# Interaction tower: x of the first two tiles by on-chip transposes, two landing buffers, and banks that rotate without restart

## The chip, the cores and the metric

One core of one Trainium2 chip. Five engines run their own instruction streams and meet at semaphores: TensorE (PE; its weight loads are listed as PEld), VectorE (DVE), ScalarE (ACT), GpSimd (POOL) and SyncE (SP), which here only issues DMAs. The metric is the device time of one execution in microseconds; the time given for a kernel is the median of its runs.

## The reference

Ids pick one row of 32 numbers from each of 32 tables, for 1024 examples. Two compressed interaction layers (128 features each) and a small dense tower follow:

```python
e = jnp.stack([tbl_f[ids[:, f]] for f in range(32)], axis=1)     # 1024 x 32 fields x 32 d

def _cin_forward(inputs, filters):                                # filters: 32*32 -> 128, 32*128 -> 128
    x0 = inputs; prev = inputs; outs = []
    for W in filters:
        z = jnp.einsum('bhd,bmd->bhmd', x0, prev)
        b, h, m, d = z.shape
        cur = jax.nn.relu(jnp.einsum('bpd,pn->bnd', z.reshape(b, h * m, d), W[0]))
        prev = cur; outs.append(cur)
    return jnp.sum(jnp.concatenate(outs, axis=1), axis=-1)

h = jnp.concatenate([cin, dense_ctx], axis=1)                     # 256 + 16
h = relu(h @ W_top1 + b_top1); h = relu(h @ W_top2 + b_top2); y = h @ W_top3
```

## The kernel before

The batch is cut into 8 blocks of 128 examples, and a block into 8 **tiles** of 4 values of d, so there are 64 tiles of 4 x 128 = 512 columns (`TPB` = 8, `DG` = 4, `C` = 512).

**A block's x.** GpSimd gathers the 32 fields of a block into `landing` (examples on partitions) with one indirect DMA a field (line 295). TensorE turns them with 8 transposes (line 702, into `a_bank[2]` and `l1_bank`), ScalarE copies them out to `x_t` (`turn_out`, line 370), and SP writes them to DRAM as `x_rows` (`write_x_rows`, line 237: 8 DMAs, 32 fields and 16 of them again, so that a roll by any number of fields is a plain window). For each tile SP then loads five arrays `xb` of 128 x 512 from `x_rows` (`load`, lines 251 and 253): array 0 holds the 32 fields four times, array c the fields rolled by 4c-3 to 4c. There are two sets of `xb`, by the tile's parity. ScalarE also copies a block's landing to `e_ring` with d ahead of the field (`keep_scalars`, line 379) and each tile's part of that to `x_now` (`copy_x`, line 391): the per-example scalars of layer 2.

**Layer 1 of a tile.** ScalarE copies array 0 to the PSUM bank `x_bank` (`base`, line 399), VectorE multiplies it by the four rolled arrays (`products`, line 536, giving `z`), ScalarE squares (`square`, lines 405 and 408), VectorE takes the low part of the square (`stack_low`, line 542). TensorE does four fp32 matmuls, which the trace lists as two halves each (line 714), and one small one (line 717) into `l1_bank`. ScalarE writes the relu as `p_hi` (line 385), VectorE the rest as `p_lo` (line 548) and a running sum (line 557).

**Layer 2 of a tile** is 16 steps, the **groups** `at` = 0 to 15: column group j = at // 4, a quarter of the fields each. A group is three matmuls into one of three `a_bank`s and three into one of three `d_bank`s (lines 726 to 728); then ScalarE scales the four 128-column parts of the a bank by the examples' scalars into `scaled` (line 418), and VectorE does the same with the d bank and adds (`mixed`, line 610). GpSimd adds four groups to one with three adds (line 303), and after the fourth column group folds the sums with two more.

The order on each engine is written out by hand: the small jobs of layer 1 for the tiles t+1 and t+2 stand behind fixed groups of tile t (`Z_AT` 1, 2, 4, 5; `SQUARE_AT` 6, 7; `STACK_AT` 9; `P_AT`, `P_LO_AT` 10; `SUM1_AT` 12; TensorE's layer 1 of tile t+1 behind groups 1, 3, 5, 7 and 8).

**Which bank a group gets** is worked out for a pair of tiles, and the pairs start anew: 32 groups are not a multiple of three banks.

```python
        def bank(par, at, banks):
            n = PAIRS * par + at
            return n % banks, next(d for d in range(1, 2 * PAIRS) if (n - d) % (2 * PAIRS) % banks == n % banks)
...
                    which, before = bank(par, at, D_BANKS)
                    wait(pe, d_added, PAIRS * t + at + 1 - before)
```

So the first two groups of an even tile write banks that were used two groups ago, not three. The 8 transposes of the next block stand in the first odd tile of a block, behind its last group, and the gathers of a block are spread over 26 column groups of the block before.

Of the kernel before, what the change touches and what calls it, by code (L numbers as in the profile page):

```python
# [29 lines left out]
N = 128  # L30
P = 128
# [9 lines left out]
D_BANKS, A_BANKS = 3, 3  # L41
PAIRS = DG * HALF

BASE_AT, Z_AT, SQUARE_AT, STACK_AT = 0, (1, 2, 4, 5), (6, 7), 9
X_AT, P_AT, P_LO_AT, SUM1_AT, SUM2_AT, KEEP_AT = 5, 10, 11, 12, 13, 14
L1_AT = (0, 1, 0, 1, 0, 1, 0, 1, 1)
POOL_OPS = 3 * DG + 2
AHEAD_FROM = 2
# [7 lines left out]
HALF_B = 512  # L56

def build_cin_tower(nc, dense_t, ids, tables, w0_pairs, w0_swapped, w0_last, w1, wt1, bt1, wt2, bt2, wt3, out):
    ctx = ExitStack()  # L60
    with ctx:
# [6 lines left out]

# [8 lines left out]
        ids_now = sb("ids_now", [P, F], I32)  # L77
        landing = sb("landing", [P, F, D])
# [7 lines left out]
        x_now = sb("x_now", [P, 2, DG, F])  # L86
# [4 lines left out]
        a_fold = sb("a_fold", [P, DG, 2 * N])  # L91
# [35 lines left out]
        wt1_sb = landing[:, :, :].rearrange(flat).rearrange("p (k n) -> p k n", n=H1)  # L127
# [4 lines left out]
        d_bank = [ctx.enter_context(nc.psum_tensor(f"d_bank{i}", [P, HG, N], F32)) for i in range(D_BANKS)]  # L132
        a_bank = [ctx.enter_context(nc.psum_tensor(f"a_bank{i}", [P, HG, N], F32)) for i in range(A_BANKS)]
# [3 lines left out]
        turn_banks = (a_bank[2][:, :, :].rearrange(flat), l1_bank[:, :])  # L137
# [6 lines left out]
        gathered = sem("gathered")  # L144
# [4 lines left out]
        ids_moved = sem("ids_moved")  # L149
# [3 lines left out]
        w1_ready = sem("w1_ready")  # L153
        turned = sem("turned")
        turned_out = sem("turned_out")
        e_ready = sem("e_ready")
        x_ready = sem("x_ready")
# [26 lines left out]
        def there(t):  # L184

            return not isinstance(t, int) or t < T

        def wait(eng, semaphore, value):

            if not isinstance(value, int) or value > 0:  # L190
                eng.wait_ge(semaphore, value)

        def bank(par, at, banks):

            n = PAIRS * par + at
            return n % banks, next(d for d in range(1, 2 * PAIRS) if (n - d) % (2 * PAIRS) % banks == n % banks)

        def pool_steps(t, k):

            return POOL_OPS * t + k  # L200

        def over_tiles(eng, pair_of_tiles, between):

            pairs = TPB // 2

            def block_of_tiles(b):
                pair_of_tiles(b * pairs, b, True)
                if not isinstance(b, int) or b < BT - 1:
                    between(b + 1)
                for i in range(1, pairs):  # L210
                    pair_of_tiles(b * pairs + i, b, False)

            for b in range(BT):
                block_of_tiles(b)
# [4 lines left out]
        def _(sp):  # L219
# [26 lines left out]
            def load(t, par):  # L246

                wait(sp, stack_ready, t - 1)
                sp.wait_ge(x_rows_out, 128 * ((t >> 3) + 1))  # L250
# [4 lines left out]
            def pair_of_tiles(u, b, first):  # L255
                for par in range(2):
                    if there(2 * u + par + 4):
                        load(2 * u + par + 4, par)

            write_x_rows(0)  # L260
            for t in range(4):
                load(t, t % 2)
            over_tiles(sp, pair_of_tiles, write_x_rows)

            sp.wait_ge(x_ready, T - TPB)
# [14 lines left out]
        def _(pool):  # L281
# [6 lines left out]
            def move_ids(b):  # L288
                wait(pool, gathered, 16 * F * b)
                nc.gpsimd.tensor_copy(ids_now[:, :], ids_all[:, bass.ds(b, 1), :].rearrange(  # L290
                    "p a f -> p (a f)")).then_inc(ids_moved, 1)

            def gather(b, fields):
                for f in fields:
                    nc.gpsimd.indirect_dma_start(landing[:, f, :], None, tables[f], bass.IndirectOffsetOnAxis(  # L295
                        ap=ids_now[:, f:f + 1], axis=0)).then_inc(gathered, 16)

            def free_landing(b):
                wait(pool, e_ready, b)
                wait(pool, turned, 2 * b)  # L300
# [4 lines left out]
            def tile(t, b, k, ahead, late):  # L305

                par = k % 2
                for j in range(DG):
                    if ahead and (k, j) == (AHEAD_FROM, 2):  # L310
                        pool.wait_ge(ids_moved, b + 3)
                    ring = HALF * (j % 2)
                    at = 3 * j
                    for half in range(2):
                        pool.wait_ge(d_added, PAIRS * t + HALF * j + 2 * half + 2)
# [5 lines left out]
                    if ahead and (k, j) == (AHEAD_FROM, 1):  # L321
                        free_landing(b + 2)
                        move_ids(b + 2)
                    if k >= AHEAD_FROM and ahead:
                        gather(b + 2, at_slot.get((k, j), ()))
                    if k == 0 and late:
                        gather(b + 1, at_slot.get((k, j), ()))
                pool.wait_ge(pool_summed, pool_steps(t, 3 * DG))
                add(a_fold[:, :, :], a_sum[:, :, 0:2 * N], a_sum[:, :, 2 * N:4 * N])
                pool.wait_ge(pool_summed, pool_steps(t, 3 * DG + 1))  # L330
                wait(pool, combined, t - 1)
                add(a_part[:, par, :, :], a_fold[:, :, 0:N], a_fold[:, :, N:2 * N])

            move_ids(0)
            pool.wait_ge(ids_moved, 1)
            gather(0, range(F))
            free_landing(1)
            move_ids(1)
            pool.wait_ge(ids_moved, 2)
            gather(1, range(F))  # L340

            slots = [(k, j) for k in (*range(AHEAD_FROM, TPB), 0) for j in range(DG)][2:]
            at_slot = {slot: range(F * n // len(slots), F * (n + 1) // len(slots)) for n, slot in enumerate(slots)}

            def b_tile(b, ahead, late):
                for k in range(TPB):
                    tile(b * TPB + k, b, k, ahead, late)

            b_tile(0, True, False)  # L350
            for b in range(1, BT - 2):
                b_tile(b, True, True)
            b_tile(BT - 2, False, True)
            b_tile(BT - 1, False, False)

        @block.scalar
        def _(act):
# [7 lines left out]
            def turn_out(b):  # L365

                wait(act, x_rows_out, 128 * b)
                for half, turn in enumerate(turn_banks):
                    act.wait_ge(turned, 2 * b + half + 1)
                    nc.scalar.activation(x_t[:, half * DG:(half + 1) * DG, :].rearrange("p g b -> p (g b)"),  # L370
                                         turn, ACT.Copy).then_inc(turned_out, 1)

            def keep_scalars(b):

                act.wait_ge(gathered, 16 * F * (b + 1))
                ring = e_ring[:, bass.ds((b & 1) * TPB, TPB), :].rearrange("p g (j f) -> p (g j) f", f=F)

                nc.scalar.activation(ring, landing[:, :, :].rearrange("p f d -> p d f"),
                                     ACT.Copy).then_inc(e_ready, 1)  # L380

            def layer1_out(t, par):

                act.wait_ge(l1_done, t + 1)
                nc.scalar.activation(p_hi[:, par, :], l1_bank[:, :], ACT.Relu).then_inc(p_ready, 1)

            def copy_x(t, par):

                wait(act, d_added, PAIRS * (t - 1))
                act.wait_ge(e_ready, (t >> 3) + 1)  # L390
                nc.scalar.activation(x_now[:, par, :, :].rearrange(flat),
                                     e_ring[:, bass.ds(t & (2 * TPB - 1), 1), :].rearrange(flat),
                                     ACT.Copy).then_inc(x_ready, 1)

            def base(t, u, par):

                act.wait_ge(loaded[par], 80 * (u + 1))
                wait(act, stack_ready, t)
                nc.scalar.activation(x_bank[:, :], xb[:, par, 0, :], ACT.Copy).then_inc(base_in_psum, 1)  # L399

            def square(t, step, par):

                if step == 0:
                    act.wait_ge(z_ready, CHUNKS * (t + 1))
# [5 lines left out]
            def tile(t, u, b, first, par):  # L410
                act.wait_ge(x_ready, t + 1)
                for at in range(PAIRS):
                    j, g = at // HALF, at % HALF
                    act.wait_ge(a_done, PAIRS * t + at + 1)
                    wait(act, d_added, PAIRS * t + at + 1 - 2 * HALF)
                    for h in range(HG):
                        field = 2 * HG * g + h
# [438 lines left out]
```

## Time and profile before

| | |
|---|---|
| time, median of 3 runs | 1825.65 us (1825.64 to 1825.66) |
| the profiled execution: its time, its span | 1825.45 us, 1823.6 us |
| PE busy | 1715.9 us (94% of the span), 6904 matmuls |
| PEld busy | 1292.3 us (71%) |
| DVE busy | 1459.4 us (80%) |
| ACT busy | 1359.6 us (75%) |
| POOL busy | 1488.4 us (82%), of which 251.5 us issue gathers |
| DMA | 100.08 MB, 16 engines busy 17% of the time |

The span runs from the first to the last instruction. Matmuls overlap in the pipeline, so the distance between the starts of two of them, not the length of one, is what a matmul costs. Idle time of an engine counts only where the engine that sets the end waits for it.

### The profile page before, as it was taken

The page shows a single profiled execution, that of the slowest core. Times are in us where ns is not written, and L with a number is a line of the kernel's source. Part 1 is how long each engine was busy: PE and PEld are TensorE (multiplying, and loading weights), DVE is VectorE, ACT ScalarE, POOL GpSimd, SP SyncE. Part 2 cuts the span into 40 slices and gives each one's busy share as a digit, 9 for nine tenths or more (in the row PEclk, how much of TensorE's full clock was granted, in tenths as well). Part 3 has the DMA queues.
Part 4 walks back from the last instruction along what each step waited for, and adds up shares of the span by engine and source line. Part 5 has one row for each costly group of instructions (what it writes and reads, how often), then busy time and mean ns, then how long its engine had stood idle before and what let it go on. Part 6 is the DMA issues. An engine that isn't in the chain of part 4 may idle for free.

```text
span 1823.6 us, 27538 instructions
## 1 busy us (share of the span) xinstructions
PE 1715.9 (94%) x6904; PEld 1292.3 (71%) x6904; DVE 1459.4 (80%) x4673; ACT 1359.6 (75%) x4479; POOL 1488.4 (82%) x1166
## 2 busy tenths in 40 slices
PE   0199999999999999999999999999999999999998
PEld 0077777777777777777777777777777777777775
DVE  1178888888888888888888888888888888898885
ACT  1168777877778777787778777787777877777784
POOL 7657898889898898978898898979888777777773
PEclk9999999999999999999999999999999999999999
DMA  2322111111111111121112111111111211111000
GB/s 72 97 77 71 46 54 61 58 54 59 61 46 65 61 56 46 55 76 49 47 60 71 48 51 62 53 59 58 62 47 47 75 53 43 51 58 59 26 1 0
DMA packets 68258, 100.08 MB, mean 55 GB/s; under 512 B 8641, under 2 KB 25569, under 8 KB 68098
## 3 DMA queue, kind: packets, MB, share of 16 engines
q1 hardware_dynamic: 59906, 94.11, 14.7%
q0 software_dynamic: 8192, 4.21, 2.4%
q8 instruction: 54, 0.88, 0.2%
q14 instruction: 106, 0.87, 0.1%
HBM read 92.00 MB, written 6.30 MB: 54 GB/s over the span
## 4 chain that ended last, share of the span: by engine, by line
PE 78%; DVE 11%; issue 3%; ACT 3%; DMA 2%; POOL 2%; SPq 1%; DVEq 0%; ACTq 0%
PE l_bank L714 12%; PE d_bank L726 11%; PE d_bank L727 11%; PE d_bank L728 11%; PE a_bank L726 11%; PE a_bank L727 11%; PE a_bank L728 11%; DVE mixed L610 9%; ACT scaled L418 2%; POOL landing L295 2%; DMA xb<-x_rows 2%; PE l_bank L717 1%; DVE sum L581 1%; PE a_bank L806 1%; SPq L253 0%
## 5 line engine op out<-in xcount | busy, mean ns | idle before, releaser
L418 ACT ACTIVATE scaled<-a_bank,x_now 128x128 f32<-128x128 f32 x4096 | 1169.0, 372 | 353.6 <-PE a_bank L728 325.6
L610 DVE SCALAR_TENSOR_TENSOR mixed<-d_bank,x_now,scaled 128x128 f32<-128x128 f32 x4096 | 1136.8, 342 | 263.0 <-ACT scaled L418 253.4
L303 POOL TENSOR_TENSOR pair<-mixed 128x512 f32<-128x512 f32 x512 | 664.7, 1309 | 218.7 <-DVE mixed L610 202.4
L726 PE MATMUL a_bank<-w1h,p_hi 128*128 128x512 f32 x1024 | 507.1, 495 | 10.6 <-DVE p_lo L548 9.6
L726 PE MATMUL d_bank<-w1h,p_hi 128*128 128x512 f32 x1024 | 407.5, 398 | 17.1 <-DVE mixed L610 16.9
L728 PE MATMUL d_bank<-w1h,p_lo 128*128 128x512 f32 x1024 | 405.3, 396 | 0.0
L727 PE MATMUL d_bank<-w1l,p_hi 128*128 128x512 f32 x1024 | 405.1, 396 | 0.0
L728 PE MATMUL a_bank<-w1h,p_lo 128*128 128x512 f32 x1024 | 403.6, 394 | 0.0
L727 PE MATMUL a_bank<-w1l,p_hi 128*128 128x512 f32 x1024 | 403.1, 394 | 0.0
L303 POOL TENSOR_TENSOR a_sum<-pair 128x512 f32<-128x512 f32 x256 | 333.1, 1301 | 20.1
L295 POOL DMA_INDIRECT landing<-in_tbl,ids_now x256 | 251.5, 983 | 54.3 <-issue 30.6
L714 PE MATMUL l_bank<-z,w 128*128 128x512 f32 x512 | 262.9, 596 | 24.6 <-DVE z L536 24.6
L726 PEld LDWEIGHTS a_bank<-w1h,p_hi 128*128 128x128 f32 x1024 | 193.9, 189 | 108.3 <-issue 70.3
L727 PEld LDWEIGHTS a_bank<-w1l,p_hi 128*128 128x128 f32 x1024 | 193.6, 189 | 94.4 <-issue 60.2
L726 PEld LDWEIGHTS d_bank<-w1h,p_hi 128*128 128x128 f32 x1024 | 192.9, 188 | 77.0 <-DVE mixed L610 34.3
L728 PEld LDWEIGHTS a_bank<-w1h,p_lo 128*128 128x128 f32 x1024 | 192.9, 188 | 45.3
L728 PEld LDWEIGHTS d_bank<-w1h,p_lo 128*128 128x128 f32 x1024 | 193.0, 189 | 44.3
L727 PEld LDWEIGHTS d_bank<-w1l,p_hi 128*128 128x128 f32 x1024 | 193.0, 188 | 42.8
L536 DVE TENSOR_TENSOR z<-x_bank,xb 128x512 f32<-128x512 f32 x256 | 173.5, 680 | 61.6 <-ACT x_bank L399 61.6
L303 POOL TENSOR_TENSOR a_fold<-a_sum 128x1024 f32<-128x1024 f32 x64 | 154.1, 2408 | 2.5
L714 PEld LDWEIGHTS l_bank<-z,w 128*128 128x128 f32 x512 | 97.3, 190 | 48.9 <-issue 27.2
L303 POOL TENSOR_TENSOR a_part<-a_fold 128x512 f32<-128x512 f32 x64 | 82.9, 1295 | 5.0
(85 smaller groups left out, 580.2 us busy)
## 6 DMA issues: line engine op xcount, KB each, us to landing
xb<-x_rows SPq DMA_DIRECT2D x320, 256.0 KB
landing<-in_tbl,ids_now POOLq DMA_INDIRECT x256, 3.5
x_rows<-x_t SPq DMA_DIRECT2D x32, 128.0 KB, 2.7
x_rows<-x_t SPq DMA_DIRECT2D x32, 64.0 KB, 3.7
landing<-in_wt SPq DMA_DIRECT2D x1, 512.0 KB, 6.4
e_ring<-in_wt SPq DMA_DIRECT2D x1, 512.0 KB, 11.3
w<-in_w_pairs SPq DMA_DIRECT2D x1, 256.0 KB, 3.2
mixed<-in_w_swapped SPq DMA_DIRECT2D x1, 256.0 KB, 2.8
```

Source lines behind the costliest of these rows:

```text
L295: nc.gpsimd.indirect_dma_start(landing[:, f, :], None, tables[f], bass.IndirectOffsetOnAxis(ap=ids_now[:, f:f + 1], axis=0)).then_inc(gath ...
L303: nc.gpsimd.tensor_tensor(out_, in0, in1, ALU.add).then_inc(pool_summed, 1)
L418: last = nc.scalar.activation(scaled[:, at % (2 * HALF), h * N:(h + 1) * N], a_bank[bank(par, at, A_BANKS)[0]][:, h, :], ACT.Copy, scale=x ...
L536: nc.vector.tensor_tensor(z[:, par, k, :], x_bank[:, :], xb[:, par, k + 1, :], ALU.mult).then_inc(z_ready, 1)
L581: nc.vector.scalar_tensor_tensor(out=sum2[:, :], in0=new, scalar=0.0, in1=sum2[:, :], op0=ALU.max, op1=ALU.add).then_inc(combined, 1)
L610: last = nc.vector.scalar_tensor_tensor(out=mixed[:, slot, cols], in0=d_bank[bank(par, at, D_BANKS)[0]][:, h, :], scalar=x_now[:, par, j, ...
L714: nc.tensor.matmul(l1_bank[:, :], w0[:, k, :], z[:, par, k, :], start=k == 0, stop=False)
L717: nc.tensor.matmul(l1_bank[:, :], w0_stack[:, :], z_stack[:, par, :], start=False, stop=True).then_inc(l1_done, 1)
L726: nc.tensor.matmul(o, p_hi[:, par, cols], hi, start=True, stop=False)
L727: nc.tensor.matmul(o, p_hi[:, par, cols], lo, start=False, stop=False)
L728: return nc.tensor.matmul(o, p_lo[:, par, cols], hi, start=False, stop=True)
L806: last = nc.tensor.matmul(o, w[:, k, n], h[:, k, cols], start=k == 0 and part == 0, stop=k == H1 // P - 1 and part == 2)
```

## The change

- The first two tiles take no x from DRAM. ScalarE and VectorE copy the landed block 0 into ten arrays with examples on partitions, 5 a tile (4 copies of the fields, rolled; `roll`, `ROLLED_BY_ACT`, `ROLLED_BY_DVE`), four transposes turn each (`spread_fields`), ScalarE copies the unrolled one out (`base_out`), and VectorE multiplies straight from PSUM. Their four rolled arrays sit in the banks of layer 2. SP loads only tiles 2 to 63.
- Two landing buffers, by the block's parity; the first has 48 rows, since 16 fields are copied behind the 32. 46 gathers go out ahead of the first tile, then one behind each column group. Ids are read from `ids_all`; `ids_now` and its copies are gone, and so are `x_now` and its copies: the scalars are read from `e_ring`.
- Banks rotate over all 1024 groups (`bank_no`), and every group waits for the one three before it.
- The next block's transposes move from the second tile of a block to the fifth and sixth, in two halves, both through `l1_bank`; `keep_scalars` is cut into four pieces in the sixth tile.
- In tile 0 the small jobs for tile 2 stand later: base behind group 8, products behind 9, 10, 11, 13, squares behind 13, 14, the low part behind 15. Loops over pairs of tiles become loops over tiles; GpSimd's first fold is in place.

```diff
-D_BANKS, A_BANKS = 3, 3
+BANKS = 3
+FIRST_BANK = 2
...
+TURN_TILE, KEEP_AT = TPB - 4, (2, 3, 8, 9)
+GATHERED_FIRST = 46
+ROLLED_BY_ACT = ((0, 0), (0, 3), (0, 4), (1, 0), (1, 4))
+ROLLED_BY_DVE = ((0, 1), (0, 2), (1, 1), (1, 2), (1, 3))
...
+def base_at(t):
+    return 8 if t == 0 else 0
+def z_at(t):
+    return (9, 10, 11, 13) if t == 0 else (1, 2, 4, 5)
+def square_at(t):
+    return (13, 14) if t == 0 else (6, 7)
+def stack_at(t):
+    return 15 if t == 0 else 9
...
+        first_turn = (a_bank[FIRST_BANK][:, :, :].rearrange(flat), l1_bank[:, :])
+        spread_bank = [bank_[:, :, :].rearrange(flat) for bank_ in (a_bank[0], d_bank[0], a_bank[1], d_bank[1])]
+        base1_bank = a_bank[FIRST_BANK][:, :, :].rearrange(flat)
...
+        def roll_in_out(t, c):
+            first = 0 if c == 0 else CHUNKS * (c - 1) + 1
+            rows = landing[0][:, first:first + F, DG * t:DG * (t + 1)]
+            part, field, d_step = (list(step) for step in rows.ap)
+            return (rolled(t, c).rearrange("p (j q f) -> p q f j", q=4, f=F),
+                    bass.AP(rows.tensor, rows.offset, [part, [field[0] if c else 0, 4], field, d_step]))
...
+        def group_no(t, at):
+            return PAIRS * t + at
+        def bank_no(t, at):
+            return (group_no(t, at) + FIRST_BANK) % BANKS
...
@@ sync @@
+            for t in range(2, T):
+                if t % TPB == 0:
+                    write_x_rows(t // TPB)
+                load(t)
...
@@ gpsimd, behind a_sum of column group j @@
+                    if GATHERED_FIRST + DG * t + j < BT * F:
+                        gather(GATHERED_FIRST + DG * t + j)
...
@@ scalar, tile @@
+                    if t + 2 < T and at == base_at(t):
+                        base(t + 2)
...
+                        if t % TPB == TURN_TILE and at == PAIRS - 1:
+                            turn_out(b, 0, l1_bank[:, :])
+                        if t % TPB == TURN_TILE + 1 and at == 0:
+                            turn_out(b, 1, l1_bank[:, :])
+                        if t % TPB == TURN_TILE + 1 and at in KEEP_AT:
+                            keep_scalars(b, KEEP_AT.index(at), len(KEEP_AT))
...
@@ scalar, ahead of the tiles @@
+            act.wait_ge(gathered[0], all_gathered(0))
+            for t, c in ROLLED_BY_ACT[0:3]:
+                roll(t, c)
+            for half in range(2):
+                turn_out(0, half, first_turn[half])
+            base_out(0, x_bank[:, :])
+            act.wait_ge(base_in_sbuf, 1)
+            for step in range(SQUARES):
+                square(0, step)
+            for t, c in ROLLED_BY_ACT[3:]:
+                roll(t, c)
+            base_out(1, base1_bank)
+            for piece in range(len(KEEP_AT)):
+                keep_scalars(0, piece, len(KEEP_AT))
+            layer1_out(0)
...
@@ vector, ahead of the tiles @@
+            dve.wait_ge(gathered[0], all_gathered(0))
+            nc.vector.tensor_copy(landing[0][:, F:F + F // 2, :], landing[0][:, 0:F // 2, :]).then_inc(extended, 1)
+            for t, c in ROLLED_BY_DVE:
+                to, of = roll_in_out(t, c)
+                nc.vector.tensor_copy(to, of).then_inc(rolled_dve, 1)
             for k in range(CHUNKS):
+                products(0, k)
+            stack_low(0)
+            low_part(0)
+            sum_layer1(0)
             for k in range(CHUNKS):
+                products(1, k)
...
@@ tensor @@
+            def spread_fields(t, c, bank_):
+                turns = rolled(t, c)
...
+                for j in range(DG):
+                    last = nc.tensor.transpose(bank_[:, j * P:(j + 1) * P], turns[:, j * P:(j + 1) * P], ident[:, :])
+                last.then_inc(spread, 1)
...
+                    wait(pe, a_scaled, n + 1 - BANKS)
...
+                    wait(pe, d_added, n + 1 - BANKS)
...
+                        if t % TPB == TURN_TILE and at == PAIRS - 2:
+                            pe.wait_ge(gathered[b % 2], all_gathered(b))
+                            pe.wait_ge(sum1_added, t + 2)
+                            transposes(b, 0, l1_bank[:, :])
+                        if t % TPB == TURN_TILE + 1 and at == 0:
+                            pe.wait_ge(turned_out, 2 * b + 1)
+                            transposes(b, 1, l1_bank[:, :])
...
@@ tensor, ahead of the tiles @@
+            for half in range(2):
+                transposes(0, half, first_turn[half])
+            spread_fields(0, 0, x_bank[:, :])
+            for k in range(CHUNKS):
+                spread_fields(0, k + 1, spread_bank[k])
+            pe.wait_ge(turned_out, 1)
+            spread_fields(1, 0, base1_bank)
+            for k in range(CHUNKS + 1):
+                layer1(0, k)
+            for k in range(CHUNKS):
+                spread_fields(1, k + 1, spread_bank[k])
```

## Rows read from the trace of the kernel before

**Rows 1.** Windows: length, busy time by engine, granted clock, DMA share, GB/s.

```profile
0.00:90.77 90.77, 7.89 (x18) 4.03 (x18) 13.91 (x20) 12.47 (x15) 63.44 (x70) 0.97 0.32 84
90.77:1789.66 1698.89, 1680.30 (x6781) 1270.62 (x6782) 1433.80 (x4638) 1332.17 (x4441) 1417.51 (x1093) 1.00 0.17 54
1789.66:1823.60 33.94, 27.71 (x107) 17.68 (x105) 11.65 (x17) 14.95 (x24) 7.40 (x4) 1.00 0.00 0
1760.60:1789.66 29.06, 26.67 (x111) 19.71 (x110) 26.29 (x80) 23.44 (x76) 21.81 (x15) 1.00 0.00 1
```

**Rows 2.** Timeline, 48 to 91 us: start us, length us, engine and line; idle before, releaser.

```profile
48.69 1.09 PE L702 MATMUL a_bank<-ident,landing 128*128 128x128 f32 x4 [48.69 <-DMA landing<-in_tbl,ids_now]
51.29 3.87 SPq L237 DMA_DIRECT2D x_rows<-x_t  x8
56.66 0.67 SPq L251 DMA_DIRECT2D xb<-x_rows  x1
...
73.77 0.60 ACT L399 ACTIVATE x_bank<-xb 128x512 f32<-128x512 f32 x1 [20.34 <-DMA xb<-x_rows]
75.25 5.72 PE L714 MATMUL l_bank<-z,w 128*128 128x512 f32 x8 [24.62 <-DVE z L536]
80.40 0.79 PE L717 MATMUL l_bank<-z_stack,w_stack 96*128 96x512 f32 x1
90.77 0.76 PE L726 MATMUL a_bank<-w1h,p_hi 128*128 128x512 f32 x1 [9.57 <-DVE p_lo L548]
```

**Rows 3.** Windows, one tile each: tiles 0, 31 and 32, columns as in rows 1.

```profile
90.77:121.42 30.65, 29.41 (x105) 21.53 (x106) 20.40 (x66) 19.66 (x68) 13.55 (x12) 0.91 0.22 84
915.23:941.16 25.93, 25.93 (x106) 19.79 (x105) 22.15 (x73) 20.44 (x70) 23.61 (x20) 1.00 0.19 54
941.16:967.89 26.73, 26.22 (x107) 19.71 (x106) 22.26 (x73) 20.53 (x70) 24.76 (x20) 1.00 0.17 53
```

**Rows 4.** Timeline of PE and DVE where tile 32 starts (941.16), and of tile 31's start.

```profile
915.92 0.40 PE L726 MATMUL d_bank<-w1h,p_hi 128*128 128x512 f32 x1
...
942.52 0.50 PE L726 MATMUL d_bank<-w1h,p_hi 128*128 128x512 f32 x1 [0.51 <-DVE mixed L610]
...
939.12 0.68 DVE L557 SCALAR_TENSOR_TENSOR sum<-l_bank,sum 128x512 f32<-128x512 f32 x1
941.35 2.15 DVE L610 SCALAR_TENSOR_TENSOR mixed<-d_bank,x_now,scaled 128x128 f32<-128x128 f32 x8
```

**Rows 5.** Groups by line and shape: count, busy us, mean ns of one, idle before.

```profile
L379 ACT ACTIVATE e_ring<-landing 128x1024 f32<-128x1024 f32 x8 | 16.8, 2102 | 0.0
L462 ACT ACTIVATE wt2h<-e_ring 128x1024 fp32r<-128x1024 f32 x1 | 1.1, 1080 | 0.0
L536 DVE TENSOR_TENSOR z<-x_bank,xb 128x512 f32<-128x512 f32 x256 | 173.5, 680 | 61.6 <-ACT x_bank L399 61.6
L571 DVE COPY sum<-zeros 128x512 f32<-128x512 f32 x8 | 3.3, 413 | 0.0
```

**Rows 6.** Timeline of PE behind the last group of tile 33: a block's transposes.

```profile
993.82 0.60 PE L702 MATMUL a_bank<-ident,landing 128*128 128x128 f32 x4
...
994.61 0.47 PE L726 MATMUL a_bank<-w1h,p_hi 128*128 128x512 f32 x1
```

**Rows 7.** Timeline of ACT in tile 31, which starts at 915.23.

```profile
916.17 1.14 ACT L418 ACTIVATE scaled<-a_bank,x_now 128x128 f32<-128x128 f32 x4 [0.30 <-issue]
```

**Rows 8.** Timeline of POOL in tile 31, and all gathers (ns min/median/max).

```profile
922.67 2.41 POOL L303 TENSOR_TENSOR a_fold<-a_sum 128x1024 f32<-128x1024 f32 x1
...
926.58 2.54 POOL L303 TENSOR_TENSOR pair<-mixed 128x512 f32<-128x512 f32 x2
...
930.63 0.97 POOL L295 DMA_INDIRECT landing<-in_tbl,ids_now  x1
931.62 2.54 POOL L303 TENSOR_TENSOR pair<-mixed 128x512 f32<-128x512 f32 x2
...
L295 POOL DMA_INDIRECT landing<-in_tbl,ids_now x256: 940/962/4603, 3.7 to 1398.2; - x128
```

More of the change, by code:

```diff
@@ L253, in load @@
                     sp.dma_start(xb[:, par, k + 1, :], rolls(4 * k + 1, 4, 1, t)).then_inc(loaded[par], 16)
[L255 to L258, printed above, removed]
             write_x_rows(0)
[L261 to L266, printed above, removed]
+            for t in range(2, T):
+                if t % TPB == 0:
+                    write_x_rows(t // TPB)
+                load(t)
+            sp.wait_ge(d_added, PAIRS * (T - TPB))
             sp.wait_ge(e_ready, BT)
@@ L387, in copy_x @@
[L387 to L399, printed above, removed]
@@ L401, in square, with keep_scalars @@
-            def square(t, step, par):
+                act.wait_ge(turned, 2 * b + half + 1)
+                nc.scalar.activation(x_t[:, half * DG:(half + 1) * DG, :].rearrange("p g b -> p (g b)"),
+                                     turn, ACT.Copy).then_inc(turned_out, 1)
+            def keep_scalars(b, piece, pieces):
+                act.wait_ge(gathered[b % 2], all_gathered(b))
+                tiles, rows = TPB // pieces, D // pieces
+                at = (b % 2) * TPB + piece * tiles
+                ring = e_ring[:, at:at + tiles, :].rearrange("p g (j f) -> p (g j) f", f=F)
+                last = nc.scalar.activation(ring, landing[b % 2][:, 0:F, piece * rows:(piece + 1) * rows].rearrange(
+                    "p f d -> p d f"), ACT.Copy)
+                if piece == pieces - 1:
+                    last.then_inc(e_ready, 1)
@@ L432, in tile @@
-                    if not there(t + 1) and at == FEATURES2_AT - 1:
-                        features2_high(0)
-                    if first and par == 1 and at == KEEP_AT and not (isinstance(b, int) and b == BT - 1):
-                        keep_scalars(b + 1)
-            def pair_of_tiles(u, b, first):
-                for par in range(2):
-                    tile(2 * u + par, u, b, first, par)
+                    if t + 2 < T and at == base_at(t):
+                        base(t + 2)
+                    if t + 2 < T and at in square_at(t):
+                        square(t + 2, square_at(t).index(at))
@@ L757, in tile @@
+                    if t + 1 < T and at < len(L1_AT):
                         for k in range(sum(L1_AT[:at]), sum(L1_AT[:at + 1])):
-                            layer1(t + 1, k, 1 - par, b_turned)
-            def pair_of_tiles(u, b, first):
-                for par in range(2):
-                    tile(2 * u + par, b if first or (isinstance(b, int) and b == BT - 1) else b + 1, par)
+                            layer1(t + 1, k)
             pe.wait_ge(ident_made, 2)
-            transposes(0)
@@ L771, in _ @@
+            for k in range(CHUNKS):
+                spread_fields(1, k + 1, spread_bank[k])
             pe.wait_ge(w1_ready, 1)
-            over_tiles(pe, pair_of_tiles, transposes)
+            for t in range(T):
+                tile(t)
             pe.wait_ge(a_scaled, PAIRS * T)
```

361 lines of the change are left out of this document (161 added, 200 removed).

## The prediction

> **What bounds the kernel now.** I read the windows by stage first. The execution falls into 90.77 us before the first group of layer 2, 1698.89 us of 64 tiles, and 33.94 us of dense tower [rows 1]. In the tiles TensorE is busy 1680 of 1699 us at a granted clock of 1.00 (2.4 GHz); in the first stretch it is busy for 8 us. So two questions decide: how long a tile is against what TensorE needs for it, and what the first 91 us wait for.
>
> The windows by tile answer the first. Tile 31 takes 25.93 us with TensorE busy throughout; tile 32 takes 26.73 with the same work [rows 3]. The starts show where 0.80 us goes: in tile 31 the first d group starts 0.69 us into the tile, in tile 32 1.36 us, and the view names VectorE's `mixed` [rows 4]. VectorE's own row fits: groups 14 and 15 of tile 31 are one run of 2.15 us from 941.35, half of it ends at 942.4, and 0.1 us later TensorE goes on. This is the restart of the banks: group 0 of an even tile waits for the bank of group 14, two groups before it, where every other group waits for the third before it. Group 1 loses the remaining 0.1 us.
>
> It adds up over the kernel: 64 x 25.93 = 1659.5, and 1698.89 is 39.4 more. Tile 0 accounts for 4.7 of it (30.65), tile 63 for 3.1 (29.06) [rows 1, 3], seven blocks' transposes for 7 x 0.79 = 5.5 (993.82 to 994.61 [rows 6]); the remaining 26.0 is 0.84 for each of the 31 even tiles from 2 to 62.
>
> The timeline answers the second. Gathering block 0 ends at 48.7; then x goes through DRAM: written from 51.29, read from 56.66, in place for ScalarE at 73.77, layer 1 from 75.25, first group at 90.77 [rows 2]. TensorE does 8 us of work there.
>
> **The banks (term 1).** With every group waiting for the third before it, an even tile has the waits of an odd one, and the odd ones show that these cost nothing. Gain 26.0. It is no new capacity: VectorE is busy 22.15 of 25.93 us in tile 31, ScalarE 20.44 [rows 3], and VectorE's last group of tile 31 ends at 943.50, 2.34 us into tile 32, where group 2's d matmuls, which then wait for it, stand about 4.3 us in (five banks at 0.69 and a quarter of layer 1).
>
> **The start (term 2).** What is removed is the path 51.29 to 75.25 and the second tile's load behind it. What stands there now, from 48.7 on, engine by engine.
>
> ScalarE: three rolled copies, two copies of x out, one `base_out`, two squares, a rolled copy. The contiguous ones cost 0.60 for 512 elements (73.77 [rows 2]). A rolled copy writes single elements far apart; no row shows that. Below it the contiguous 0.60; above it the only strided copy, 2.10 us for 1024 elements where a contiguous one takes 1.08 [rows 5], so 1.05 for 512. I take 1.05, being nearest in kind. That gives 51.85 after three, 53.05 with x out, 53.65 with the base, 54.85 with the squares, 55.9 with tile 1's first rolled copy.
>
> By the Trainium skill (SBUF — State Buffer, "Door 1: The DMA port swizzle"), accesses that leave a 16-byte line each time pay extra. The trace agrees for reads (2.10 against 1.08); here it is the writes that jump. If they paid, the sum below would stand; if only reads did, it would be 0.9 us lower.
>
> VectorE: copying 16 fields 0.41 (a contiguous 128x512 copy), five rolled copies at 0.68 (the ordinary 128x512 operation [rows 5]; 0.41 and 1.05 as bounds), ready at 52.5; products from 53.7 at 0.62 apiece, done at 56.2.
>
> TensorE: 48 transposes instead of 8. The first four here took 1.09 us, about 0.22 apiece with the pipeline's tail off [rows 2]; amid the tiles eight take 0.79, 0.10 apiece [rows 6]. Eight and then twenty at 0.22 end at 55.0, four more for tile 1's base, from 55.9, at 56.8. Layer 1 of tile 0 took from 75.25 to 81.19, 5.94 us [rows 2], since it began at half pace: nine matmul starts in 5.15 us. At the full pace, by tile 31's 25.93 less 32 banks at 0.69 (915.23 to 915.92 [rows 3, 4]), it is 3.8. I take 5.94: same instructions, same place. Then 62.75; ScalarE's relu 0.65 and VectorE's low part 0.75 give 64.2. Meanwhile the last 16 transposes run, at 0.10 within that time. **First group at 64.2 instead of 90.77.** Bounds: 60.9 with 0.60 a copy and layer 1 at 3.8; 68.4 with rolled copies at twice 1.05 (four stand ahead of tile 1's transposes). The four pieces of `keep_scalars`, about 0.7 apiece, end near 60.5, behind the matmuls' cover; without it each us there is a us of start. Gain 26.6.
>
> The Trainium skill (TensorE: Matmul & The Clock Gate, "Part 4: PE-mode transpose") says that transposes don't bring the clock up. No stretch here has enough of them to show it. By it the sum would stand; if they did count, it would be 2.5 us lower.
>
> **Tiles 0 and 1 (term 3).** The slow first groups of tile 0 (granted clock 0.91 in it [rows 3]) followed an idle TensorE; now it comes straight from matmuls, so I drop that. New is the crowding behind group 9: four products and two other small jobs, then the low part, where a steady tile has four small ones, so VectorE falls about 1.5 us back. At group 13 ScalarE's square waits for the product behind VectorE's group 13, and ScalarE's groups 14 and 15 stand behind it: held some 4 us. A bank leaves it about 2 us (done 0.94 + 1.14 after TensorE began [rows 7], next wanted three groups or 4.2 after), and VectorE's groups 14 and 15 come late too. I take 3.0 us in place of 4.7; bounds 1 and 5. Tile 2's x is wanted at 64.2 + 16.6 = 80.8 (eight groups, layer 1, and ScalarE's 2.1); turned out at 53.05, written in 5.4 and loaded in 17.1 (51.29, 56.66, 73.77 [rows 2]), it is there at 75.5.
>
> **Handing over a block (term 4).** Still 0.79 of transposes. Now the first half waits for the sum behind VectorE's group 12 (in tile 31 it ends at 939.80, and TensorE ends group 14 two banks ahead of 941.16, at 939.77 [rows 3, 4]): 0.1. The second half needs `l1_bank` emptied by ScalarE behind group 15: from the sixth tile's start, ScalarE ends that at 1.3, TensorE group 0 at 1.4, no wait. Then ScalarE does group 0 to 2.4, base to 3.0, the second copy to 3.7, while TensorE, through group 1 at 3.2, waits for it before layer 1: 0.6 with the semaphore. Together 1.5 a block, 10.5 for seven, instead of 5.5; bounds 0.8 and 2.5 a block. SP's `write_x_rows` and the load of the block's first tile stand behind that copy: 3.7 + 5.4 + 17.1 = 26.2 into a tile of 26.9; base wants it 2.1 into the next, 29.0. Hidden, by 2.8 us. The loads behind it on SP's queue keep a tile's slack.
>
> **GpSimd.** A column group with one gather takes 926.58 to 931.62 = 5.04, both folds 922.67 to 926.58 = 3.9 [rows 8]. Four and the folds: 24.1 of 25.93, covered; a block's last gather goes out in column group 1 of the fifth tile, and is wanted behind group 14. Dropping the id copies, `x_now` and folding in place free engines that nobody waits for: nothing.
>
> **The sum.** 64.2 + 1659.5 + 3.0 + 10.5 + 3.1 (tile 63) + 33.9 (tower, untouched) = 1774.2 span. The profiled execution lay 1.85 above its span, the median 0.20 above that: **1776.3 us**, 49 less than 1825.65.
>
> **Rivals.**
> The clock is up when layer 1 begins: its last four transposes cost 0.4 less, layer 1 3.8 in place of 5.94, so the first group is at 61.7 and the time **1773.8**. For: 28 transposes nearly without a gap; against: nothing in the trace shows that they count.
>
> x comes late at a block's first tile. Were the rows written as slowly as a load beside them makes it, say 10 us, and the load 17.1, base would be 1.8 us late, most of which the banks cover; a few us more and each is paid seven times: **1777 to 1795**. For: a slack of 2.8 only; against: SP's queue is empty then.
>
> The even tiles don't get shorter, because another engine's lag stands right behind the restart wait: 31 x 0.80 stay, **1801**. For: VectorE's lag of 2.34 us carried over each boundary; against: odd tiles carry it too and run clean.
>
> Slower than before: GpSimd becomes the bound. A gather with its gap costs 0.99 (930.63 to 931.62 [rows 8]); at 1.46 GpSimd fills the tile, and as 210 gathers stand in 52 tiles, from about 1.7 the whole gain is gone, at 2.0 the time is **1890**. For: gathers now stand in every tile and read their ids elsewhere; against: of 256 the median is 0.962 us, and the 4.6 is a single one [rows 8].
>
> **Chances.** The forecast 0.60, clock up 0.18, x late 0.08, even tiles unchanged 0.08, GpSimd 0.04, something in between that eats all 0.02. Terms at their bounds move the forecast by -3.3 -2 -4.9 and +4.2 +2 +7: 1766 to 1790. That takes in the clock and most of the late x, so the range is 1767 to 1790. A change of 0.2%, 3.7 us, is what a measurement can tell; faster 0.95, same 0.01, slower 0.04.
>
> **What would show it.** Each step: the first layer 2 matmul near 64; even tiles of 25.93 with no wait on `mixed` at their first d group; rolled copies on ScalarE near 1.05; half-pace matmuls in the first layer 1; a wait of about half a us ahead of layer 1 in each block's sixth tile; none of ScalarE's base on a load. I am wrong if waits on `mixed` or `scaled` appear in ordinary tiles, or GpSimd shows no idle time.

## The result, and the profile after

The changed kernel takes **1755.93 us** (median of 4 runs, 1754.67 to 1756.13) against 1825.64 for the kernel before beside it: a ratio of 0.9617, 95% interval 0.9601 to 0.9634, 69.7 us less. Forecast were 1776.3 and a range from 1767: the sign is right, the gain is 20 us larger, below the range. The profiled execution took 1754.67 us with a span of 1752.7, which stands against the forecast's span of 1774.2.

The windows by stage and by tile of the kernel after (columns as in [rows 1] and [rows 3]): start, tiles, tower; then tiles 0, 1, 31 and 32, and the two tiles in which a block's transposes stand.

```profile
0.00:61.66 61.66, 10.87 (x57) 8.61 (x58) 14.86 (x22) 17.53 (x22) 46.41 (x48) 1.00 0.30 69
61.66:1718.70 1657.04, 1651.11 (x6783) 1265.93 (x6782) 1436.58 (x4642) 1317.78 (x4399) 1431.01 (x1107) 1.00 0.18 56
1718.70:1752.70 34.00, 27.71 (x107) 17.72 (x105) 11.65 (x17) 14.94 (x24) 7.40 (x4) 1.00 0.00 1
...
61.66:87.52 25.86, 25.86 (x108) 19.73 (x106) 20.85 (x65) 17.17 (x59) 17.89 (x17) 1.00 0.34 104
87.52:115.64 28.12, 26.43 (x106) 19.49 (x105) 23.71 (x78) 22.38 (x76) 23.01 (x19) 1.00 0.23 64
864.84:890.45 25.61, 25.61 (x106) 19.72 (x105) 22.15 (x73) 20.25 (x69) 22.94 (x19) 1.00 0.17 55
890.45:916.07 25.62, 25.62 (x107) 19.72 (x106) 22.15 (x73) 20.26 (x69) 22.96 (x19) 1.00 0.17 55
166.87:193.35 26.48, 26.27 (x111) 20.04 (x109) 23.02 (x75) 20.27 (x69) 23.83 (x20) 1.00 0.13 41
193.35:219.68 26.33, 26.33 (x110) 20.04 (x109) 21.30 (x70) 22.94 (x75) 21.75 (x18) 1.00 0.32 91
```

Read tiles 31 and 32 first. The even one is as short as the odd one, as forecast; but both take 25.61 us where the odd tile of before took 25.93 [rows 3], with TensorE busy throughout in either. 64 x 0.32 = 20.5 us: that is nearly the whole miss of 21.5 in the span. Nothing waits less, since there was nothing left to wait for; TensorE's own matmuls follow each other more closely.

The timeline of TensorE shows how. First the kernel before late in tile 31, then the kernel after: the first and last of thirteen consecutive layer-2 matmuls, twelve spacings apart.

```profile
934.19 0.40 PE L726 MATMUL a_bank<-w1h,p_hi 128*128 128x512 f32 x1
...
936.97 0.40 PE L726 MATMUL a_bank<-w1h,p_hi 128*128 128x512 f32 x1
```

```profile
884.33 0.39 PE L737 MATMUL d_bank<-w1h,p_hi 128*128 128x512 f32 x1
...
887.05 0.39 PE L737 MATMUL d_bank<-w1h,p_hi 128*128 128x512 f32 x1
```

2.78 us against 2.72: 232 ns apart before, 226.7 after, at a granted clock of 1.00 (2.4 GHz) in both. Over the trace the starts lie 226 or 227 ns apart in groups 10 to 15 of a tile; in groups 2, 4, 6 and 8, which follow a layer-1 matmul, they are still 232, and in groups 3, 5 and 7 they are 229.

The start, in the timeline of the kernel after (answers to [rows 2]):

```profile
48.73 1.09 PE L702 MATMUL a_bank<-ident,landing 128*128 128x128 f32 x4 [48.73 <-DMA landing<-in_tbl,ids_all]
...
51.31 1.06 PE L715 MATMUL a_bank<-ident,xb 128*128 128x128 f32 x4
52.17 0.65 PE L715 MATMUL d_bank<-ident,xb 128*128 128x128 f32 x4
52.65 0.60 PE L715 MATMUL a_bank<-ident,xb 128*128 128x128 f32 x4
53.09 0.60 PE L715 MATMUL d_bank<-ident,xb 128*128 128x128 f32 x4
55.75 0.63 PE L715 MATMUL a_bank<-ident,z 128*128 128x128 f32 x4 [2.07 <-ACT z L460]
56.22 3.60 PE L725 MATMUL l_bank<-z,w 128*128 128x512 f32 x8
...
61.66 0.47 PE L737 MATMUL a_bank<-w1h,p_hi 128*128 128x512 f32 x1
...
48.62 1.24 ACT L460 ACTIVATE z<-landing 128x512 f32<-128x512 f32 x1 [30.30 <-DMA landing<-in_tbl,ids_all]
...
54.53 1.08 ACT L460 ACTIVATE z<-landing 128x512 f32<-128x512 f32 x1
...
49.08 2.84 DVE L676 COPY xb<-landing 128x512 f32<-128x512 f32 x5
...
88.93 0.59 ACT L385 ACTIVATE x_bank<-xb 32x512 f32<-32x512 f32 x1 [3.62 <-DVE z L541]
...
90.74 0.50 PE L737 MATMUL a_bank<-w1h,p_hi 128*128 128x512 f32 x1 [1.42 <-ACT scaled L398]
```

The first group stands at 61.66, not 64.2. Four transposes take 0.86 us up to 52.17 (0.21 apiece) and 0.44 from 52.65 on (0.11), and layer 1, at 56.22, runs at full pace. The last two lines are the crowding behind tile 0. The granted clock in the windows of TensorE there (length, busy time, granted clock, DMA share, GB/s) reads 1.00 at both paces:

```profile
51.00:52.00 1.00, 1.00 (x7) 1.00 0.00 0
52.00:53.00 1.00, 1.00 (x10) 1.00 0.12 16
```

So the doubling is read from the pace alone. That 0.21 is the pace of 1.2 GHz shows in a run below, the one with all buffers behind w1 shifted: where its granted clock reads 0.50 (from 56.6 us on), the last transpose takes 0.21 us and layer 1 starts a half matmul every 0.85; from 60 on, at 1.00, every 0.43.

### The profile page after: what moved, and what is told of

It reads as the page before. It is cut to its first block, busy times and chain, and to the rows that moved or that the text cites. A ratio compares the mean times of both kernels' runs of the same rounds, so it can differ in the third digit from the quotient of the medians.

```text
span 1752.7 us, 27741 instructions
## 1 busy us (share of the span) xinstructions
PE 1689.7 (96%) x6944; PEld 1292.3 (74%) x6944; DVE 1463.1 (83%) x4679; ACT 1350.2 (77%) x4444; POOL 1484.8 (85%) x1158
## 4 chain that ended last, share of the span: by engine, by line
PE 91%; DVE 3%; POOL 2%; ACT 2%; issue 2%; DMA 0%; DVEq 0%; ACTq 0%
PE a_bank L738 13%; PE a_bank L737 13%; PE a_bank L739 13%; PE l_bank L725 13%; PE d_bank L739 13%; PE d_bank L738 12%; PE d_bank L737 12%; DVE mixed L615 2%; POOL landing L311 2%; ACT scaled L398 1%; PE l_bank L728 1%; PE a_bank L831 1%; PE l_bank L702 0%; DVE sum L563 0%; PE a_bank L838 0%
## 5 line engine op out<-in xcount | busy, mean ns | idle before, releaser
L398 ACT ACTIVATE scaled<-a_bank,e_ring 128x128 f32<-128x128 f32 x4096 | 1168.6, 372 | 328.3 <-PE a_bank L739 307.0
L615 DVE SCALAR_TENSOR_TENSOR mixed<-d_bank,e_ring,scaled 128x128 f32<-128x128 f32 x4096 | 1136.5, 345 | 218.4 <-ACT scaled L398 203.7
L737 PE MATMUL d_bank<-w1h,p_hi 128*128 128x512 f32 x1024 | 399.2, 390 | 2.4 <-DVE mixed L615 2.4
L739 PE MATMUL d_bank<-w1h,p_lo 128*128 128x512 f32 x1024 | 400.6, 391 | 0.0
L738 PE MATMUL d_bank<-w1l,p_hi 128*128 128x512 f32 x1024 | 399.4, 390 | 0.0
L311 POOL DMA_INDIRECT landing<-in_tbl,ids_all x256 | 253.1, 989 | 47.0 <-issue 16.9
L541 DVE TENSOR_TENSOR z<-x_bank,xb 128x512 f32<-128x512 f32 x248 | 169.0, 682 | 0.0
L315 POOL TENSOR_TENSOR a_sum<-a_sum 128x1024 f32<-128x1024 f32 x64 | 154.0, 2406 | 1.8
L315 POOL TENSOR_TENSOR a_part<-a_sum 128x512 f32<-128x512 f32 x64 | 83.0, 1296 | 5.0
```

The costliest lines, as they stand in the source:

```text
L311: nc.gpsimd.indirect_dma_start(landing[b % 2][:, f, :], None, tables[f], bass.IndirectOffsetOnAxis(ap=ids_all[:, b, f:f + 1], axis=0)).the ...
L315: nc.gpsimd.tensor_tensor(out_, in0, in1, ALU.add).then_inc(pool_summed, 1)
L398: last = nc.scalar.activation(scaled[:, at % (2 * HALF), h * N:(h + 1) * N], a_bank[bank_no(t, at)][:, h, :], ACT.Copy, scale=e_ring[:, t ...
L541: nc.vector.tensor_tensor(z[:, par, k, :], one, other, ALU.mult).then_inc(z_ready, 1)
L615: last = nc.vector.scalar_tensor_tensor(out=mixed[:, slot, cols], in0=d_bank[bank_no(t, at)][:, h, :], scalar=e_ring[:, t % (2 * TPB), fie ...
L737: nc.tensor.matmul(o, p_hi[:, par, cols], hi, start=True, stop=False)
```

## The experiments

**All buffers behind w1 shifted.** One line ahead of `landing`:

```
+        shift = sb("shift", [P, 32])
```

> The changed kernel with 128 unused bytes ahead of the landing buffers, so that every buffer behind them, p_hi, p_lo, z, scaled and mixed among them, lies 128 bytes further on; no instruction differs. Theory A (the 0.32 us that every tile lost comes from where the buffers lie, since w1 stayed at its address and the others moved against it): consecutive layer-2 matmuls start about 232 ns apart again instead of 226.7, an ordinary tile takes 25.93 us, the time is 1755.9 + 64 x 0.32 = about 1776. Theory B (the rotation of the banks itself gives TensorE the faster pace) and theory C (less traffic of the other engines does: the copies of x_now and of the ids are gone): nothing changes, 1755.9, tiles of 25.61.

Measured: 1772.05 us (ratio 0.9704, 0.9688 to 0.9720). Its tiles 31 and 32:

```profile
875.69:901.62 25.93, 25.93 (x106) 19.77 (x105) 22.16 (x73) 20.30 (x69) 22.94 (x19) 1.00 0.17 54
901.62:927.56 25.94, 25.94 (x107) 19.77 (x105) 22.17 (x73) 20.31 (x69) 22.94 (x19) 1.00 0.16 54
```

The old pace is back and only the pace: odd and even tiles stay alike. B and C fall. The medians differ by 16 us, not 20.5: hand-overs and the first and last tiles lose 2.5 us less at this pace, and executions of either kernel differ by some 2 us in their start (below).

**The same in the kernel before.** `ids_now` is declared last instead of ahead of `landing`:

```
-        ids_now = sb("ids_now", [P, F], I32)
         landing = sb("landing", [P, F, D])
...
         wd_stack = sb("wd_stack", [3 * F, H1], F32R)
+        ids_now = sb("ids_now", [P, F], I32)
```

> The kernel before with its 128-byte ids_now allocated behind all other buffers, so that landing and everything behind it lies 128 bytes lower (p_hi and p_lo then stand against w1 as in the changed kernel, scaled and mixed don't); no instruction differs. Theory A with the place of p_hi and p_lo: matmuls 226.7 ns apart, odd tiles 25.61 us, even ones 0.8 more, time 1825.65 - 64 x 0.32 = about 1805. Theory A with the place of scaled and mixed, theories B and C: 1825.6, tiles of 25.93 and 26.73.

Measured: 1813.42 (0.9931, 0.9915 to 0.9948), 12.5 us less instead of 20. Tiles 31 and 32:

```profile
909.04:934.66 25.62, 25.62 (x107) 19.71 (x105) 22.16 (x73) 20.45 (x70) 23.41 (x19) 1.00 0.19 56
934.66:961.35 26.69, 25.90 (x106) 19.63 (x105) 22.29 (x73) 20.53 (x70) 24.65 (x20) 1.00 0.18 54
```

The odd tile gains its 0.31, the even one 0.04 [rows 3]: TensorE reaches the restart sooner, VectorE empties the bank when it always did (27.2 us after the start of tile 31 in both kernels), and the wait takes up what the matmuls gave. So I was wrong on the even tiles, and the two gains need each other.

**The restart put back in the kernel after.**

```
-            return (group_no(t, at) + FIRST_BANK) % BANKS
+            return (group_no(t % 2, at) + FIRST_BANK) % BANKS
...
+        def bank_free(t, at):
+            n = group_no(t % 2, at)
+            return group_no(t, at) + 1 - (2 if n < 2 else 5 if n == 2 else 3)
...
-                    wait(pe, a_scaled, n + 1 - BANKS)
+                    wait(pe, a_scaled, bank_free(t, at))
```

The wait on `d_added` changes in the same way.

> The changed kernel with the banks restarted at each even tile, with the waits as in the kernel before; all else as changed. Theories A and C: odd tiles keep 25.61 us and 226.7 ns a matmul, each even tile from 2 to 62 gets 0.8 us longer by its wait on mixed, 1755.9 + 31 x 0.8 = about 1781. Theory B: the pace falls back as well, tiles of 25.93 and 26.73, about 1801. If another engine's lag had set the even tiles (a rival of the prediction), no change: 1755.9.

Measured: 1787.15 (0.9786, 0.9770 to 0.9802). Tiles 31 and 32, and then the timeline where tile 32's first d group stands:

```profile
882.10:907.71 25.61, 25.61 (x106) 19.72 (x105) 22.15 (x73) 20.31 (x69) 22.95 (x19) 1.00 0.18 55
907.71:934.37 26.66, 25.91 (x106) 19.64 (x105) 22.25 (x73) 20.39 (x69) 22.97 (x19) 1.00 0.17 52
```

```profile
909.30 0.50 PE L741 MATMUL d_bank<-w1h,p_hi 128*128 128x512 f32 x1 [0.75 <-DVE mixed L619]
```

The pace stays, and the wait on `mixed` is back. It costs 31 us where 25 were expected: 1.05 in tile 32, against the 0.80 of the old pace. By tile starts the even tiles from 2 to 60 cost 31.3 us more than after. Theory B is out once more, and so is the rival of the even tiles: with the wait gone nothing else held them.

**Which buffer?** Four runs move one group of buffers each, one moves all. The first:

```
+        shift = sb("shift", [P, 32])
         p_hi = sb("p_hi", [P, 2, C], F32R)
         p_lo = sb("p_lo", [P, 2, C], F32R)
+        shift_back = sb("shift_back", [P, 96])
         scaled = sb("scaled", [P, 2 * HALF, HG * N])
```

The others have the same lines at the places and sizes that their expectations name.

> The changed kernel with 128 unused bytes ahead of p_hi and 384 ahead of scaled: p_hi and p_lo alone move by 128 bytes, scaled and all behind it by 512, the rest stays. If what counts is where TensorE's stationary operand p lies: matmuls 232 ns apart, tiles of 25.93 us, about 1772 as with everything shifted. If it is z, the landing buffers, scaled or mixed: 226.7 ns, 25.61 us, 1755.9. Whether layer 1 of tile 0 meets the full clock is worth 2.2 us either way.

> The changed kernel with 128 unused bytes ahead of scaled: scaled, mixed and all behind them move by 128 bytes, p_hi, p_lo and what lies before them stay. If the place of p counts: nothing changes, 1755.9 and tiles of 25.61 us. If the place of scaled and mixed against w1 counts (writes of ScalarE and VectorE beside TensorE's reads): 1772 and 25.93.

> The changed kernel with 256 unused bytes ahead of p_hi and 256 ahead of scaled: p_hi and p_lo alone move by 256 bytes, scaled and all behind it by 512. If p and w1 have to lie alike to 512 bytes, or w1's own 512-byte line counts: 232 ns, 1772. If p only has to lie at an odd multiple of 128 bytes, or alike with w1 to 256: 226.7 ns, 1755.9. If p does not matter at all: 1755.9.

> The changed kernel with 128 unused bytes ahead of all buffers, w1 among them: nothing moves against anything, all lies 128 bytes further on. If the place of one operand against the other counts: 226.7 ns, 1755.9. If an operand's own address counts (p at an even multiple of 128 bytes): 232 ns, 1772.

> The changed kernel with 128 unused bytes ahead of w1h and 384 ahead of w0: w1h and w1l alone move by 128 bytes, all behind them, p among it, by 512. If it is p against w1 that counts: 232 ns a matmul, tiles of 25.93 us, about 1771. If p must lie alike with another buffer (z, w0, the scalars): 226.7 ns, 25.61, 1754 to 1756.

Measured, in this order: 1771.82 (p by 128 bytes), 1755.29 (`scaled` and what follows), 1755.28 (p by 256), 1754.13 (all) and 1775.19 (w1 alone). Tile 31 with p moved by 128, with all moved, and with w1 alone moved:

```profile
872.60:898.53 25.93, 25.93 (x107) 19.77 (x105) 22.16 (x73) 20.26 (x69) 22.97 (x19) 1.00 0.18 54
```

```profile
864.42:890.03 25.61, 25.61 (x106) 19.71 (x105) 22.15 (x73) 20.31 (x69) 22.99 (x19) 1.00 0.17 55
```

```profile
875.57:901.54 25.97, 25.97 (x106) 19.76 (x105) 22.16 (x73) 20.25 (x69) 22.94 (x19) 1.00 0.17 55
```

It is where `p_hi` and `p_lo`, which TensorE loads as stationary operands, lie against `w1h` and `w1l`, which stream meanwhile: 0 or 256 bytes over, 226.7 ns; 128 over, about 232. Neither one's own address counts (all moved: no loss), nor the place of `scaled` and `mixed`.

**How fine, and does every load pay?** p moved by 64 bytes; `p_lo` alone by 128, in the same way.

> The changed kernel with 64 unused bytes ahead of p_hi and 448 ahead of scaled: p_hi and p_lo alone move by 64 bytes against w1. The runs with 0, 128 and 256 bytes gave 226.7, 232 and 226.7 ns a matmul. If the pace goes by which half of 256 bytes an operand's start lies in: p at 192 of 256 is in w1's half (w1 at 128), 226.7 ns and 1755. If any offset that is no multiple of 256 costs: 232 ns and 1772, or something between, about 229 and 1764.

> The changed kernel with 128 unused bytes ahead of p_lo and 384 ahead of scaled: p_lo alone lies in the other half of 256 bytes, so one of three layer-2 matmuls has a stationary operand that lies badly. If each such load pays by itself: 1/3 of the 16 us, tiles of 25.72, about 1760. If one is enough to put the stream out of step: 232 ns throughout and 1771. If only p_hi counts: 1755.

Measured: 1781.12 and 1771.72. Tile 31 of each:

```profile
878.56:904.64 26.08, 26.08 (x107) 19.74 (x105) 22.18 (x73) 20.32 (x69) 22.98 (x19) 1.00 0.17 55
```

```profile
872.75:898.66 25.91, 25.91 (x106) 19.82 (x105) 22.15 (x73) 20.29 (x69) 22.95 (x19) 1.00 0.17 53
```

The idea of halves was wrong: 64 bytes cost more than 128 (233 to 234 ns in nearly every group). And one badly placed load in three costs nearly what three cost: the spacings of tile 31 go 233, 234, 227 behind each other, so two of three pay. It is not a price per load.

**Layer 1's operands.** Groups 2 to 9 still lie at up to 232 ns; z, then w0, moved by 128, in the same way.

> The changed kernel with z and z_stack, which layer 1 streams, moved by 128 bytes, p_hi and all behind by 512. In the changed kernel the six layer-2 matmuls of the group behind a layer-1 matmul still start 232 ns apart and the group after it 228.9; those of groups 10 to 15 226.7. If only the pair p and w1 counts: no change, 1755. If p loaded while z streams counts as well (z now lies in the other half against p): the matmuls behind layer 1 get slower, or the lock that groups 10 to 15 have comes later, up to 1760. A gain, down to 1746, only if it is z that now puts TensorE out of step.

> The changed kernel with w0 and w0_stack, which layer 1 loads as stationary operands, moved by 128 bytes, all behind them by 512. If the load of w0 while w1 streams follows the same rule as the load of p: each tile's five layer-1 matmuls come 5 to 10 ns later apiece and groups 2 to 9 stay at 232 ns or get slower, at most 0.2 us a tile, 1755 to 1768. If it is only p and w1: 1755.

Measured: 1753.75 and 1754.40, tiles of 25.61 and 25.62: no time in either. With w0 moved the groups behind a layer-1 matmul fall back into step sooner (groups 5 and 7 at 226.7 instead of 229.0) and group 9 later (231.1, 227.5 before), so the pattern has to do with it; what makes it stays open.

**Do transposes bring the clock up?** 195 transposes of the identity fill TensorE in the kernel before while x goes through DRAM.

```
             transposes(0)
+            for k in range(195):
+                nc.tensor.transpose(d_bank[0][:, k % HG, :], ident[:, :], ident[:, :])
```

> The kernel before with 195 transposes of the identity into a free bank behind the first eight, so that TensorE turns for about 23 us while x goes through DRAM; nothing reads them. If transposes bring TensorE's clock up: they take 0.11 us apiece after the first ones at 0.22, layer 1 of tile 0 takes 3.8 us instead of 5.94, the first group starts at 88.7 instead of 90.77, and the time is 1823.5; up to 2 us less if the slow first groups of tile 0 go too. If transposes do not count: 0.22 apiece (43 us, so layer 1 starts at 94 and all comes about 17 us later, 1843), layer 1 5.94 as before.

Measured: 1825.82 (1.0001, 0.9992 to 1.0011). The timeline of TensorE, then its windows:

```profile
50.05 22.45 PE L768 MATMUL d_bank<-ident 128*128 128x128 f32 x195
74.86 5.37 PE L714 MATMUL l_bank<-z,w 128*128 128x512 f32 x8 [2.36 <-DVE z L536]
```

```profile
72.00:75.00 3.00, 0.64 (x6) 1.00 0.35 111
75.00:76.00 1.00, 1.00 (x3) 0.99 0.32 113
76.00:79.00 3.00, 3.00 (x4) 0.50 0.34 112
```

The first half of the expectation came, the gain did not. The transposes took 22.45 / 195 = 0.115 us apiece, so by their pace they do count. But they ran out 2.36 us ahead of layer 1, and the granted clock went to 0.50 (1.2 GHz) from 76 on; layer 1 gained only 0.3 of 2.1 us. That it stays up without the idle stretch this run doesn't show.

**The idle stretch filled in the kernel after.** 12 such transposes between tile 0's last rolled copy and tile 1's base:

```
+            for k in range(12):
+                nc.tensor.transpose(d_bank[2][:, k % HG, :], ident[:, :], ident[:, :])
             pe.wait_ge(turned_out, 1)
             spread_fields(1, 0, base1_bank)
```

What it is to prevent, in the run with all buffers behind w1 shifted (timeline and window of TensorE):

```profile
56.87 5.13 PE L726 MATMUL l_bank<-z,w 128*128 128x512 f32 x8
...
57.00:59.00 2.00, 2.00 (x4) 0.50 0.63 148
```

> The changed kernel with 12 transposes of the identity into a free bank behind the last rolled copy of tile 0, so that TensorE is idle for at most some 1.2 us ahead of tile 1's base, where it now idles for 1.0 to 2.4; nothing reads them. In eight profiles with this start layer 1 of tile 0 ran at full pace in six (3.60 us for the eight records) and at 1.2 GHz in two (5.10, 5.13), in both behind an idle stretch of 1.9 to 2.0 us. If that idle stretch is what lets the clock fall: full pace, 3.60, the first group by 61.7, every execution within 0.5 us of 1754. If the clock falls by something else: a half-paced layer 1 can still appear, and the times spread over 2 us as they do now. If the transposes get in the way of tile 1's base: the first group up to 1.3 us later.

Measured: 1754.38 (1753.95 to 1756.31), so not within 0.5 us. (Ten profiles had this start by then, layer 1 at full pace in eight; the expectation miscounts.) The timeline of the start, then the windows of TensorE in tile 1:

```profile
55.77 0.63 PE L715 MATMUL a_bank<-ident,z 128*128 128x128 f32 x4 [0.97 <-ACT z L460]
56.24 3.60 PE L725 MATMUL l_bank<-z,w 128*128 128x512 f32 x8
```

```profile
89.50:90.50 1.00, 0.00 (x0) 1.00 0.00 0
...
92.50:93.50 1.00, 1.00 (x4) 0.68 0.00 0
93.50:94.50 1.00, 1.00 (x3) 0.50 0.00 0
```

Layer 1 runs at full pace, which doesn't show that the filling helped: eight of ten had this pace without it. And this execution lost 1.6 us elsewhere: TensorE is idle around 90 in the crowding of tile 1, the clock goes to 0.50 at 93, and tile 1 takes 29.75 us instead of 28.12. Of the thirteen profiles with this start two lose some 2 us in layer 1 and four some 1.6 in tile 1. Idle TensorE stood ahead of each, and ahead of many that kept the clock, 2.07 us in the kernel after itself. What decides between them is open; the spread from 1753.7 to 1756.3 is of that size.

No version beats the changed kernel by more than executions of one kernel differ (2.4 us in the last run).

## Why the prediction was right or wrong

**The pace (64 x 25.93 = 1659.5): wrong, and most of the miss.** I took the odd tile of before for what TensorE needs, because it was busy throughout. It was busy with matmuls 5 ns further apart than they had to be. The step that failed is the sentence that dropping the id copies, `x_now` and folding in place gives nothing: it priced these edits by what they execute and not by what they move. Dropping `ids_now` shifted p by 128 bytes against w1. In its place: 64 x 25.61 = 1639.0, 20.5 us less. The start took off 2.5 more; hand-overs and the last two tiles put 1.5 back. None of my rivals and no bound had room for it, since none of them varied the pace of the matmuls in a tile. With the old pace put back, by moving all behind w1 or p alone by 128 bytes, the kernel takes 1772.05 or 1771.82: 16 us more, and inside the range.

The profiled execution of the first of these has a span of 1772.8 against the forecast's 1774.2. It is the slowest of four, with layer 1 at half pace as I had taken it, so it stands nearest to the forecast's premises; the medians are some 4 us below 1776.3, and most of that is the start.

**Banks (term 1): right.** At the old pace an even tile goes from 26.73 to 25.93 us, 0.80 for the 0.84 forecast; at the new pace the same edit is worth 31 us.

**Start (term 2): 61.66 for 64.2.** The rolled copies were priced right, 1.08 to 1.24 us on ScalarE for 1.05, 0.57 on VectorE for 0.68. The Trainium skill (SBUF — State Buffer, "Door 1: The DMA port swizzle") has jumping accesses pay; the trace agrees for ScalarE's copies whose writes jump, at 1.08 to 1.24 against 0.60. What was off is mainly layer 1: 3.8 us, not 5.94. The likelier of my two cases was the wrong one; the rival "clock up" gave 61.7. The step that failed is "nothing in the trace shows that they count": here transposes went from 0.21 to 0.11 us at 52.2 with nothing but transposes ahead, and layer 1 started at full pace. The Trainium skill (TensorE: Matmul & The Clock Gate, "Part 4: PE-mode transpose") says the clock doesn't come up for them; these traces contradict it, and the measurement decides.

**Tiles 0 and 1 (term 3): right.** 0.25 + 2.51 = 2.8 us for 3.0, and by the mechanism forecast: ScalarE's square waits 3.62 us for z, the bank behind it comes 1.42 late. The loads were no matter: ScalarE's base of tile 2 waits for none.

**Hand-over (term 4): right in the sum, partly by luck.** 26.48 + 26.33 - 2 x 25.61 = 1.6 a block for 1.5. But the waits lie otherwise. The timeline of TensorE at a block's transposes and at the layer 1 behind them:

```profile
190.89 0.39 PE L739 MATMUL d_bank<-w1h,p_lo 128*128 128x512 f32 x1
191.49 0.63 PE L702 MATMUL l_bank<-ident,landing 128*128 128x128 f32 x4 [0.21 <-DVE sum L563]
...
196.32 0.40 PE L739 MATMUL d_bank<-w1h,p_lo 128*128 128x512 f32 x1
196.71 1.12 PE L725 MATMUL l_bank<-z,w 128*128 128x512 f32 x2
```

With the 0.23 between matmuls taken off, the first half waits 0.37 us for the sum where 0.1 was forecast, and layer 1 waits 0.16 where 0.6 was. No base waits for a load, so "x late" didn't occur. **GpSimd: right**, 22.94 us of 25.61 in tile 31. Tiles 62 and 63 cost 0.3 + 3.5 for 3.1, the tower 34.0.

The sum with what was measured: 61.66 + 1639.0 + 2.8 + 11.3 + 3.8 + 34.0 = 1752.6, for a span of 1752.7.

## What to carry to other kernels

Adding, dropping or resizing a buffer moves all that are declared behind it. Where TensorE is busy throughout, compare the spacing of its matmuls before taking "busy" for "as fast as it goes", and try stationary and streamed operands placed alike to 256 bytes: here 128 bytes decided over 16 to 19 us. A gain in pace shows only where no wait takes it back: here it was 12.5 us with the restart and 16 without.

## What the runs showed of the hardware

- The pace of 128x512 matmuls went by the distance between the operand that is loaded and the one that streams: 0 or 256 bytes over a multiple of 256 gave 226.7 ns, 128 about 232, 64 233.3. Other distances weren't tried, and why it is so no row shows.
- Transposes alone raised TensorE's pace (0.21 to 0.11 us), in stretches whose granted clock reads 1.00 throughout; the fall behind an idle stretch does show there, as 0.50.
